# Reordering the turns that interleave the output projection, the second input of the FFN and the FFN's first slice

**Profile.** How to read it: one execution, slowest core, us unless ns; L and a number is a source line. 1 busy time by engine, 2 the same in 40 slices (tenths; PEclk the granted TensorE clock), 3 DMA queues, 4 the chain that set the end, 5 groups by cost and what they waited for, 6 DMA issues and landing times.

```text
span 1094.0 us, 20836 instructions; the slowest of 8 cores (1074.0 to 1094.0 us)
## 1 busy us (share of the span) xinstructions
PE 924.6 (85%) x6324; PEld 549.9 (50%) x6324; DVE 771.6 (71%) x1347; ACT 549.2 (50%) x1126; POOL 125.1 (11%) x149
## 2 busy tenths in 40 slices
PE   2798699989987767676738958999999999999986
PEld 1443255545544324334326614848576685857532
DVE  4764358878864584444577798879798897879763
ACT  1234388767867365545555601917356280826400
POOL 3220000000000464432210000000000000000000
PEclk9899699989998979989868978999999999999989
DMA  9965989979891642333114870202002020202021
GB/s 195 256 155 147 214 229 212 252 210 261 253 257 36 216 164 78 97 97 97 58 59 152 266 264 11 79 20 78 20 30 69 21 78 1 78 2 78 1 74 42
DMA packets 56622, 134.23 MB, mean 123 GB/s; under 512 B 17730, under 2 KB 24130, under 8 KB 56516
## 3 DMA queue, kind: packets, MB, share of 16 engines
q1 hardware_dynamic: 50932, 124.42, 37.7%
q0 software_dynamic: 5584, 8.49, 5.5%
HBM read 117.26 MB, written 24.12 MB: 129 GB/s over the span
## 4 chain that ended last, share of the span: by engine, by line
PE 49%; DVE 5%; ACT 5%; issue 5%; DMA 1%; POOL 1%; DVEq 0%; ACTq 0%; POOLq 0%; SPq 0%
PE pA L948 19%; PE pM L986 18%; PE pC L965 5%; PE pM L920 4%; ACT tm L1064 2%; DVE apar L1331 2%; DMA tm<-w2t 1%; ACT Hs L1105 1%; ACT tm L1055 1%; POOL tm L1181 1%; PE pM L925 1%; ACT Ab L1092 1%; PE pA L898 1%; PE pA L910 1%; DVE amx L1235 0%
## 5 line engine op out<-in xcount | busy, mean ns | idle before, releaser
L948 PE MATMUL pA<-x3w,w1r 128*128 128x258 bf16 x2048 | 258.9, 276 | 4.8 <-POOL x3w L1161 2.2
L948 PEld LDWEIGHTS pA<-x3w,w1r 128*128 128x128 fp8e4 x2048 | 199.2, 98 | 37.8 <-issue 5.7
L465 ACT ACTIVATE Ex<-pS,negC 128x384 bf16<-128x384 f32 (+1 forms) x256 | 130.3, 573 | 38.6 <-PE pS L359 38.5
L1092 ACT CAST Ab<-pA 128x258 bf16<-128x258 f32 x256 | 95.8, 377 | 87.3 <-PE pA L948 66.4
L986 PE MATMUL pM<-B2all,wvs 128*128 128x512 fp8e4 x512 | 118.5, 390 | 9.7 <-DVE B2all L1324 9.6
L986 PE MATMUL pM<-B2all,tm 128*128 128x512 fp8e4 x512 | 114.1, 383 | 5.2 <-DVE tm L1274 5.1
L1331 DVE TENSOR_REDUCE apar<-Hs 128x256 f32<-128x2048 f32 x32 | 117.3, 3665 | 1.4 <-DVE apar L1336 1.4
L965 PE MATMUL pC<-Ab,diag 128*128 128x256 bf16 x480 | 80.8, 278 | 44.0 <-ACT Hs L1105 43.2
L1095 ACT ACTIVATE Hs<-pA,cws 128x256 f32<-128x256 f32 x96 | 46.2, 481 | 133.5 <-DVE tm L1306 133.5
L1105 ACT ACTIVATE Hs<-pC,cbs,mwc 128x256 f32<-128x256 f32 x160 | 92.7, 579 | 11.2 <-PE pC L965 4.8
L986 PEld LDWEIGHTS pM<-B2all,wvs 128*128 128x128 bf16 x512 | 50.4, 99 | 73.4 <-issue 18.2
(11 more groups left out here) (140 smaller groups left out, 1315.3 us busy)
## 6 DMA issues: line engine op xcount, KB each, us to landing
wst<-w1t SPq DMA_DIRECT2D x64, 512.0 KB, 7.2
wst<-w2t SPq DMA_DIRECT2D x32, 512.0 KB, 7.4
tm<-w2t SPq DMA_DIRECT2D x32, 512.0 KB, 5.6
xin<-x SPq DMA_DIRECT2D x16, 512.0 KB, 8.4
tm<-x SPq DMA_DIRECT2D x16, 512.0 KB, 4.8
x2sp<-tm SPq DMA_DIRECT2D x16, 512.0 KB, 2.9
tm<-x2sp SPq DMA_DIRECT2D x16, 512.0 KB, 4.9
out<-tm SPq DMA_DIRECT2D x16, 512.0 KB, 3.1
```

What stands on the lines that cost most here:

```text
L465: e.activation(out=Ex[u % 6][:, h * 384 + c0:h * 384 + c1], in_=pS[2 * (u % 2) + h][:, c0:c1], func=AF.Exp, bias=negC[:, 2 * p + h:2 * p + ...
L948: ins = e.matmul(pA[bank(n)][:, 0:258], w1r[:, d * DH + h * 128:d * DH + (h + 1) * 128], x3w[s % 2][:, d * 260 + 1:d * 260 + 259], start=( ...
L1092: ins = e.copy(Ab[n % RA][:, :], pA[bank(n)][:, 0:258])
```

**Starting point.**

| what | value |
|---|---|
| median of 3 runs | 1099.23 us (1096.02 to 1181.34) |
| the profiled execution | 1095.51 us, span 1094.0 us |
| busy share of the span | TensorE 85%, VectorE 71%, ScalarE 50%, GpSimd 11% |
| first product by wo (L920) | 355.20 us |
| statistics of the product of tile 2, of tile 7, of tile 15 begin (L1214) | 374.04, 430.61, 545.21 us |
| end of the maxima of the first slice (L1331); copy of its scale (L1363) | 573.21; 580.66 us |
| statistics of one tile (two L1214/L1222 kinds, L1216, L1217) | 0.70 + 0.68 + 0.21 + 0.15 us |
| row power on GpSimd (L1172, L1176) | 0.55 us |
| maximum, rounding (L1235, L1248) on VectorE | 1.21, 1.23 us |
| centring, rescaling (L1055, L1073), evacuation (L1083, L1084) on ScalarE | 1.17, 1.20, 1.01 + 0.18 us |
| a_evac, silu in a turn | 0.38, 0.59 us |
| conv_chunk, x3 transposes on TensorE | 0.49 to 0.80, 0.61 us |
| absmax (L1331) in a turn | 3.70 us |

**Reference program.**

```python
b, l, c = x.shape                       # 8, 2048, 1024
# windowed attention, 16 heads, window 128
x = x + layernorm(attention(layernorm(x)) @ wo + bo)
# FFN with ternary weights and 8-bit activations, hidden size 4096
def act_quant(x):
    scale = 127.0 / clip(max(abs(x), axis=-1), 1e-05)
    return clip(round(x * scale), -128, 127) / scale
h = act_quant(layernorm(x)) @ ternary(w1).T
h = silu(depthwise_conv1d(h, width 3) + conv_b)
x = x + layernorm(act_quant(h) @ ternary(w2).T)
```

**Modification.** All engines' programs for these turns are put in another order. TensorE transposes the next row tile before the product, and its product is cut in two halves with a chunk between them. ScalarE centres before it evacuates x3, rescales tile t - 3 in place of t - 2, ahead of the product's normalisation in place of behind it, and evacuates x3 of tile t - 4 in place of t - 3. VectorE does x2_stats and x3_quant of the older tiles ahead of o_stats. There is one turn more, and chunks begin with turn 7 in place of 6.

```diff
--- before.py
+++ after.py
@@ -759,7 +759,7 @@
     sxB4 = sxB.rearrange("p (a q) -> p a q", a=1).to_broadcast([128, 4, TS])
 
 
-    FT = 6
+    FT = 7
 
     def dg(k, c):
         return diag[:, (c * 3 + k) * 128:(c * 3 + k + 1) * 128]
@@ -854,7 +854,7 @@
                 xre_load(t)
             w1_load(0)
             w1_load(1)
-            for t in range(NT + 3):
+            for t in range(NT + 4):
                 if t < NT:
                     x2_store(t)
                     if t + 3 < NT:
@@ -862,8 +862,8 @@
                 if 2 * t + 2 < 8:
                     w1_load(2 * t + 2)
                     w1_load(2 * t + 3)
-                if t - 3 >= 4:
-                    x3_store(t - 3)
+                if t - 4 >= 4:
+                    x3_store(t - 4)
 
             for i in range(3):
                 e.wait_ge(s_x2st[i], 16 * ((NT - i + 2) // 3))
@@ -890,10 +890,10 @@
         @blk.tensor
         def _(e):
             def o_transpose(t):
-                if 1 <= t < 5:
+                if 1 <= t < 6:
                     e.wait_ge(s_oev, t)
-                elif t >= 5:
-                    e.wait_ge(s_x3ev, t - 4)
+                elif t >= 6:
+                    e.wait_ge(s_x3ev, t - 5)
                 for c in range(NC):
                     ins = e.transpose(ptr[:, c * 128:(c + 1) * 128],
                                       B2[t][:, c * 128:(c + 1) * 128], iden[:])
@@ -901,8 +901,8 @@
 
             def x3_transpose(t):
                 e.wait_ge(s_x3q, t + 1)
-                if t + 4 < NT:
-                    e.wait_ge(s_oev, t + 5)
+                if t + 5 < NT:
+                    e.wait_ge(s_oev, t + 6)
                 else:
                     e.wait_ge(s_oev, NT)
                     e.wait_ge(s_x3ev, t)
@@ -910,21 +910,22 @@
                     ins = e.transpose(ptr[:, c * 128:(c + 1) * 128], x3q[:, c * 128:(c + 1) * 128], iden[:])
                 ins.then_inc(s_x3tr, 1)
 
-            def project(t):
-                e.wait_ge(s_oev, t + 1)
-                for ofs in range(2):
+            def project(t, ofs):
+                if ofs == 0:
+                    e.wait_ge(s_oev, t + 1)
                     if t >= 2:
                         e.wait_ge(s_y, t - 1)
-                    po = pM[2 * (t % 2) + ofs]
-                    for c in range(NC):
-                        e.matmul(po[:, :], aT[t % 2][:, c * 128:(c + 1) * 128],
-                                 wvs[:, c * D + ofs * 512:c * D + (ofs + 1) * 512],
-                                 start=(c == 0), stop=False)
-                    if t == 0:
-                        e.wait_ge(s_brow, 1)
-                    ins = e.matmul(po[:, :], ones1[:, :], borow[:, ofs * 512:(ofs + 1) * 512],
-                                   start=False, stop=True)
-                ins.then_inc(s_pomm, 1)
+                po = pM[2 * (t % 2) + ofs]
+                for c in range(NC):
+                    e.matmul(po[:, :], aT[t % 2][:, c * 128:(c + 1) * 128],
+                             wvs[:, c * D + ofs * 512:c * D + (ofs + 1) * 512],
+                             start=(c == 0), stop=False)
+                if t == 0:
+                    e.wait_ge(s_brow, 1)
+                ins = e.matmul(po[:, :], ones1[:, :], borow[:, ofs * 512:(ofs + 1) * 512],
+                               start=False, stop=True)
+                if ofs == 1:
+                    ins.then_inc(s_pomm, 1)
 
             def a_chunk(n):
                 s, h = n // HCH, n % HCH
@@ -1002,17 +1003,20 @@
 
             first = first_slice()
             o_transpose(0)
-            for t in range(NT + 3):
-                if t < NT:
-                    project(t)
+            for t in range(NT + 4):
                 if t + 1 < NT:
                     o_transpose(t + 1)
+                if t < NT:
+                    project(t, 0)
                 if t >= FT:
                     next(first, None)
-                if t >= 3:
-                    x3_transpose(t - 3)
+                if t < NT:
+                    project(t, 1)
                 if t >= FT:
                     next(first, None)
+                if t >= 4:
+                    x3_transpose(t - 4)
+                if t >= FT:
                     next(first, None)
             for _ in first:
                 pass
@@ -1121,23 +1125,23 @@
                     next(first, None)
 
             o_evac(0)
-            for t in range(NT + 3):
+            for t in range(NT + 4):
                 if t + 1 < NT:
                     o_evac(t + 1)
                 if t >= FT:
                     chunks(1)
-                if t >= 3:
-                    x3_evac(t - 3)
+                if 1 <= t <= NT:
+                    centre(t - 1)
                 if t >= FT:
                     chunks(1)
-                if 1 <= t <= NT:
-                    centre(t - 1)
+                if t >= 4:
+                    x3_evac(t - 4)
+                if 3 <= t < NT + 3:
+                    x3_scale(t - 3)
+                if t >= FT:
+                    chunks(1)
                 if t < NT:
                     project_norm(t)
-                if t >= FT:
-                    chunks(1)
-                if 2 <= t < NT + 2:
-                    x3_scale(t - 2)
             for _ in first:
                 pass
             for s in range(1, NS):
@@ -1381,14 +1385,13 @@
             e.scalar_tensor_tensor(out=borow[:, :], in0=bolo, scalar=idenf[0:2, 1:2], in1=bo2,
                                    op0=ALU.mult, op1=ALU.add).then_inc(s_brow, 1)
             for t in range(NT + 2):
+                if 1 <= t <= NT:
+                    x2_stats(t - 1)
+                if t >= 2:
+                    x3_quant(t - 2)
                 if t < NT:
                     o_stats(t)
-                if 1 <= t <= NT:
-                    x2_stats(t - 1)
-                if t < NT:
                     o_bias(t)
-                if t >= 2:
-                    x3_quant(t - 2)
                 if t == FT + 4:
                     absmax(0, 0)
                 if t == FT + 7:
```

**Estimate beforehand.** No engine is full; latency round a loop through the engines sets each turn, about 17 us in series against 14.2. Loss of 48 us by tile 15 plus 5 in the tail, less some overlap, gives about 1146 us, range 1118 to 1166.

**Outcome.** Slower: a run takes 4.3% more time than it did.

The changed kernel takes 1143.12 us (median of 4 runs, 1142.16 to 1143.83) against 1097.62 us for the kernel before on the same chip: ratio 1.0427, 95% interval 1.0391 to 1.0463. It is slower by 4.3%, about 47 us: ratio and difference leave out one execution of the kernel before that ran in the chip's second, slower state (1181.34 us), while the median counts it. The profiled execution has a span of 1141.8 us.

The account below looks back on a forecast made before the run.

Parts of the forecast that it names:

- the tail: From the statistics of tile 15 to the first slice's scale: forecast to grow by about 5 us.
- some overlap that I count too strictly: Unspecified overlap in the stage, subtracted from the 48 + 5 us loss to leave about 48 us.
- absmax turns: Turns with chunks before the change, containing the middle absmax (3.7 us each): 14.2 us a turn, against about 17 after.
- hiding two absmax: The change hides the two middle absmax, 3.7 us each, behind the normalisation and the addition.
- the prediction's branch: Part of the serial chunk turn: addition 2.4, gap 0.2, statistics 1.9, centring 1.3, ScalarE chunk 1.0 us, before conv_chunk.
- The other side: Early rescaling frees q16: chunk turns 11.5 us, kernel about 1090 us; faster by over 2% 0.05, within 2% 0.10.
- the loop through the addition: VectorE does x2_stats(t-1), which needs the addition, before o_stats(t); early turns take 9.3, then 13 and 14.5 us, against 9.3.

**Why the prediction was right, and where it was not.**

The prediction was 1146 us, slower; measured were 1143.12 us against 1097.62.

- **The main cause.** The change makes VectorE round the next tile into the single buffer q16 ahead of the statistics of the product, while ScalarE empties that buffer only in the middle of the same turn, behind centring, two chunks and the evacuation of x3. With a second q16 and nothing else altered the kernel took 1103.85 us, ratio 1.0095 in place of 1.0427: this wait is 36 of the 47 us. With one q16 but the rescaling at the head of ScalarE's turn, for which x3q got a second buffer, it took 1102.91 us. The prediction named this wait, and each of the two runs removes it by another edit. The Trainium skill, "Perfetto Trace Analysis", section "Optimization Strategy", says of the same gap repeating on the engine that should be saturated that it "can mean there isn't enough SBUF/PSUM for the next tile to be allocated (buffer count, tile sizes)". The trace agrees as to the buffer: 33.8 us of waiting stood in front of the rounding in eight turns, 4.2 us in each, and a second buffer removed it; but no engine was near saturation here, VectorE was busy 6.6 us of a turn of 17.1.
- **The rest.** x2_stats of the tile just added now stands before the statistics of the next product, which closes a loop of statistics, row power, normalisation, addition, statistics, rounding. Where no chunks are woven in, turns grew from 9.3 to 13.9 us. With VectorE's new order alone in the kernel before, the early turns took 12.95 us and the kernel 1106.26 us; with two q16 and the old order in turns 0 to 6 it took 1094.71 against 1094.07 us. This order gives the early turns back only up to tile 4: from tile 4 to tile 6 two turns still took 28.2 us against 19.5, since TensorE's next transposes wait for ScalarE's evacuation of x3, which now stands behind the centring.
- **The dates, and luck in them.** Forecast were the statistics of tile 7 near 456 us and of tile 15 near 593 us; they began at 455.94 and 591.78 us. Counted from the first product, the forecast loss was 26 us by tile 7, 22 us between tile 7 and tile 15 and 5 us in the tail, and measured were 29.6, 21.2 and 1.6 us: 53 and 52.4 us in all. The first date fits so well because two errors cancel: the first product came 4.3 us earlier, and the turn from tile 6 to tile 7 took 22.5 us (17.8 before) where 14.5 had been counted, while the other early turns took at most 13.9. The prediction then took 5 us off for "some overlap that I count too strictly". No run shows such an overlap; what brought 52.4 us down to the 47.8 by which the spans differ is the first product, 4.3 us earlier on the slowest core. That time varies by up to 20 us from core to core within one execution (335.4 to 355.2 us before, 341.1 to 354.5 after), so that its agreement with the 5 us is luck.
- **A term that was wrong: the absmax.** The prediction put a turn before at 14.2 us "with its absmax turns" and credited the change with hiding two absmax of 3.7 us. They were hidden already: on two cores of the kernel before all eight turns between tile 7 and tile 15 take 13.4 us with both absmax in them. The average of 14.3 us on the slowest core comes from three turns of 15.0 to 16.2 us with a product at the lower clock level (a half product took up to 3.62 us in place of 1.9), on which the prediction says nothing. The same reading made the forecast for VectorE's new order alone miss: 1.4 us came back between tile 7 and tile 15 where 7 were expected.
- **A term of the sum that was wrong though the sum was right.** The turn was added up along the addition, the statistics and the centring; the terms make 17.4 us, which the prediction calls about 17. The chain of waits in the turns with chunks goes another way between normalisation and x3's transposes: the evacuation of the next transposed row tile, a chunk, the second half of the product, a chunk. TensorE idled 2.97 us ahead of its conv_chunk, and the half product behind it took 3.62 us where the other half took 1.89, the lower of the two clock levels. Worked out from the turn shown (490.34 to 507.45 us): the silu that the prediction's branch ends in began at 500.84 and took 0.57 us, conv_chunk could have begun 0.14 us later, at 501.55, and began at 502.73. So by that branch the turn would have been 1.2 us shorter, 15.9 us, and the prediction's terms for it were 1.5 us too long (1.4 us for conv_chunk and transposes, which took 0.94, among them), which hid the gap. By an estimate from that turn, for the seven turns alike, some 8 of the 21 us lost between tile 7 and tile 15 passed through the lower clock, which the prediction had not counted. This clock followed from the waiting: with two q16 the granted clock between 437.7 and 538 us was 0.91, in the change 0.78, before 0.94.
- **The other side.** The prediction's strongest way to no loss was that the q16 wait does not bind; turns would then be 11.5 us and the kernel 1090 us. The wait was taken away, and turns took 12.8 us and the kernel 1103.85 us, because the loop through the addition bound next. That alternative was too hopeful by the same loop that the prediction had counted for the early turns. Nor does TensorE set the 12.8 us: one turn with two q16 took 13.12 us at a granted clock of 0.87, and the same turn with the rescaling at the head took 13.11 us at 1.00.
- **Whose order it was.** VectorE's old order put back in the changed kernel gave 1132.69 us, ratio 1.0361: the time to tile 7 fell from 105.0 to 85.3 us, the turns with chunks stayed at 17.1 us, since centring then waits for statistics behind the product's second half. Neither engine's order is the cause by itself; the pairs do not fit each other.
- **What was gained.** Once q16 is not in the way, the turns with chunks are shorter than before: 104.7 us from tile 7 to tile 15 against 114.6. Of these 9.9 us only 2.7 remain against a core that was not slowed (12.8 to 13.1 us a turn but for one of 14.6, against 13.4 on the two cores of before without a slow product, 107.4 us); the other 7.2 are the long turns at the lower clock, which are gone though with two q16 some half products are still slow (2.9 to 3.4 us). The kernel with two q16 and VectorE's old order in turns 0 to 6 has this gain and is still no faster than before, since it pays 10.5 us before tile 7 (85.9 against 75.4), 8.7 of them from tile 4 to tile 6.

**What to carry to other kernels.**

In a loop woven over several engines, walk once round every cycle of waits, single buffers among them, and ask for each release whether the engine that gives it does so in the same turn or the turn before: an instruction moved across that border turns slack into the length of the turn, though every engine is half idle. Reorder the programs of the engines together, or give the buffer between them a second copy first; one moved step in ScalarE's turn, with a second x3q of 2 KB to allow it, was worth as much here as a second q16 of the same size. Before a long turn is put down to the instruction that stands in it, look at a core on which the turn is short: the absmax stood in both. A turn without the woven work has another critical loop than one with it, so that an order that costs nothing in the one can cost 3.3 us a turn in the other (9.6 to 12.95 us here).

**What the runs showed of the hardware that was not expected.**

In the kernel before, VectorE's rounding sometimes took 2.80 or 2.90 us in place of 1.23, when GpSimd was in its addition (2 of 16 on the core shown; timeline of the kernel before):

```profile
381.27 2.34 POOL L1181 TENSOR_TENSOR tm<-tm 128x1024 f32<-128x1024 f32 x1 [1.65 <-ACT tm L1064]
...
381.89 2.80 DVE L1248 TENSOR_TENSOR tm<-tm,qsc 128x1024 int16<-128x1024 f32 x1
383.56 3.09 POOL L1183 TENSOR_TENSOR diag<-sb_iden,cws 128x1152 bf16<-128x1152 bf16 x1
```

The rounding began 0.6 us after the start of GpSimd's addition and ended 1.08 us after its end, and GpSimd's next product took 3.09 us, where it took 2.11 us in the turn after. In the kernel after, all 16 roundings took 1.224 to 1.227 us: in the new order none falls into an addition, and this small gain is swallowed by the waits. The Trainium skill, "SBUF — State Buffer", section "SBUF: two separate sides", says that the two engines share a port pair as an exclusive lock, taken by GpSimd's instruction or by one of VectorE with two SBUF inputs while GpSimd's reads SBUF, and that the one that comes second "fully blocks". The rounding reads two tiles of SBUF (tm and qsc), and the rows agree within 0.2 us: the addition ended at 383.61 us, a rounding of 1.23 us from there would end at 384.84, and it ended at 384.69.

TensorE's clock also fell inside a turn: in seven of the eight turns between tile 7 and tile 15 the second half of a product, behind about 3 us of idle time and a conv_chunk, took about 3.6 us, where the first half, behind 2.2 us of idle time, took 1.89. The idle time right ahead does not decide it: before, a first half behind 1.73 us of idle time took 3.62 us, and with two q16 a first half behind 2.26 us took 3.15 us, the next one behind 2.26 us took 1.89.
